# A transformer on one core: the second layer norm's standardisation on GpSimd in place of VectorE

## The chip, the cores and the metric

The kernel runs on one core of a Trainium2 chip. The metric is the device time of one execution in microseconds, the median of several runs. The engines are TensorE (PE in the profile; PEld is its weight load), VectorE (DVE), ScalarE (ACT), GpSimd (POOL) and SyncE (SP, which issues the transfers here).

## The reference

Sixteen sequences of 512 tokens with 128 features go through a modulated (adaptive layer norm) block: an attention part, which is a whole transformer of four layers, and then a mixture of eight experts. The change is in the transformer. One of its layers, cut to what matters:

```python
xn = layer_norm(x, ln1_w[i], ln1_b[i])
x = x + mha(xn, mask, ...)            # 16 heads of 8 features, causal, with ALiBi slopes
xn = layer_norm(x, ln2_w[i], ln2_b[i])
h = gelu(xn @ ffn1_w[i].T + ffn1_b[i])
x = x + (h @ ffn2_w[i].T + ffn2_b[i])
```

with `layer_norm(x, w, b) = (x - mean) * rsqrt(var + 1e-5) * w + b`. The standardisation is the part `(x - mean) * rsqrt(var + 1e-5)`; the weight and the bias of the norm are applied later, by ScalarE, when it copies the transposed result.

## The kernel before

Three programs run one after the other: modulation, the transformer (`transformer_program`, some 3.3 ms of the time) and the experts. The transformer handles one sequence in one layer as a *step*, NSTEP = 16 x 4 = 64 steps. It is a software pipeline, written out by hand as a straight line (`run` calls `body` for it = -3 to 64 on each engine): in one body, work of several steps runs side by side. A body with number n does the exponentials and the weighted values of step n, the score maxima of step n+1, the first layer norm and the projections q and k of step n+2 (v of n+1), and the end of step n-1: the output projection, the second layer norm and the feed-forward part. In 61 bodies all of these are active; the first three and the last ones lack some.

Each body has 16 stages s, and each engine goes through them in its own fixed order, held together by semaphores (`need`). What an engine issues is done in that order, so a wait holds everything behind it on that engine.

- TensorE: in each stage two groups of scores for the exponentials (line 308, into `scoresT`), the weighted values of two stages before (line 324, into `pv`), and *work tiles*: score tiles for the maxima (line 343) and the miscellaneous tiles of the list `MISC`, among them `ln2T` in stage 11 (the transposes of the standardised second norm, line 376), `ffn1_0` to `ffn1_3` in stage 12 (line 380) and `ffn2_0` to `ffn2_3` in stages 13 to 15 (line 385). The work tiles take turns in three PSUM banks (`work0` to `work2`); a tile waits until the one three places before has been read out of its bank (`bank_free`).
- VectorE reads the score tiles (`tensor_reduce`, line 529, into `nmax`), adds the residual (`x1`, line 561, stage 7) and takes the statistics of the second norm from it (lines 510 to 515, signalled by `var2`). At the head of stage 10, ahead of that stage's three reads, stands `standardise` (line 519): four instructions of 128x128 from `x1` into `xh2`.
- ScalarE takes the exponentials (line 418), copies tiles out of PSUM (`xnT2`, line 450, is the copy of `ln2T` with weight and bias), applies `Gelu` (line 457) and splits q and k into bfloat16 parts (`high_parts` line 464 behind stages 7 and 9, `middle_parts` line 469 behind stages 8 and 10).
- GpSimd masks each stage's exponentials (a one-element addition in `words`, line 628, which holds the wait, and `affine_select`, line 630), makes the parts that are left over (`rest` in stages 7 and 9, line 615; `low` in stages 8 and 10, line 620), and in stage 8 the power -1/2 of the second norm's variance (`rs2`, line 657) and the sum `x1b` of `x1` and the feed-forward bias (line 659). The first norm's standardisation is done here already (line 643, stages 0 to 3).
- SyncE stores the parts when `low` is done, and refills the stacks of q and k, which the score tiles of the next body read.

`standardise` before:

```python
for b in range(TB):
    last = nc.vector.tensor_scalar(dst[:, b, :], src[:, b, :], mv[:, b, 0:1], rs[:, b:b + 1], ALU.subtract, ALU.mult)
last.then_inc(done, 1)
```

Of the kernel before, what the change touches and what calls it, by code (L numbers as in the profile page):

```python
# [21 lines left out]
ALU = mybir.AluOpType  # L22
# [65 lines left out]
def transformer_program(nc, NB, L, T, io):  # L88
    TB = T // P
# [3 lines left out]
    with ExitStack() as ctx:  # L93
        def sb(name, shape, dt=F32):
            return ctx.enter_context(nc.sbuf_tensor(name, shape, dt))
# [4 lines left out]
        def sem(name):  # L100
            return ctx.enter_context(nc.semaphore(name))
# [19 lines left out]
        mv2 = sb("mv2", [P, TB, 2])  # L121
        rs2 = sb("rs2", [P, TB])
        xh2 = sb("xh2", [P, TB, D])
        nhalf = sb("nhalf", [P, TB])
# [15 lines left out]
        x1 = sb("x1", [P, TB, D])  # L140
# [20 lines left out]
        ready = {n: sem(n + "_ready") for n in names}  # L161
        read = {n: sem(n + "_read") for n in names}
        per_step = {n: 1 for n in names} | {"score": NSCORE}
        var1, xh1_done = sem("var1"), sem("xh1_done")
        var2, pow2, xh2_done = sem("var2"), sem("pow2"), sem("xh2_done")
        bias_scaled = sem("bias_scaled")
        high_done, rest1, mid_done, low_done = sem("high_done"), sem("rest1"), sem("mid_done"), sem("low_done")
        nm_done = sems("nm_parts_done")
# [5 lines left out]
        def at(k, u, off):  # L174

            return 2 * k + (u + off)

        def active(k, u, off):
            return not isinstance(k, int) or 0 <= 2 * k + u + off < NSTEP

        def need(eng, s, per, n, c):

            v = n * per + c if per != 1 else n + c
            if not isinstance(v, int) or v > 0:
                eng.wait_ge(s, v)

        def need2(eng, s, per, k, u, off, back=0):

            v = k + ((u + off) // 2 + 1 - back)
            v = v * per  # L190
            if not isinstance(v, int) or v > 0:
                eng.wait_ge(s, v)
# [17 lines left out]
        def run(eng, body):  # L210

            for it in range(-3, NSTEP + 1):
                body(it // 2, it % 2)
# [280 lines left out]
        def _(dve):  # L494
# [7 lines left out]
            for p in range(2):  # L502
                for r in range(QUADS):
                    c = 24 + r % 3
                    last = nc.vector.memset(Vp[p][:, :, 4 * r:4 * r + 4, c:c + 1], 1.0)
                last.then_inc(vp_init, 1)

            def stats(src, st, mv, done):
                for b in range(TB):
                    nc.vector.bn_stats(st[:, b, :], src[:, b, :])  # L510
                dve.drain()
                for b in range(TB):
                    nc.vector.bn_aggr(mv[:, b, :], st[:, b, :])
                dve.drain()
                nc.vector.tensor_scalar(mv[:, :, 1], mv[:, :, 1], EPS, None, ALU.add).then_inc(done, 1)

            def standardise(src, mv, rs, dst, done):
                for b in range(TB):
                    last = nc.vector.tensor_scalar(dst[:, b, :], src[:, b, :], mv[:, b, 0:1], rs[:, b:b + 1], ALU.subtract, ALU.mult)  # L519
                last.then_inc(done, 1)  # L520

            def work(k, u, w):
                name, off, t = WORK[w]
                n, p, src = at(k, u, off), (u + off) % 2, W[w % BANKS]
# [52 lines left out]
            def body(k, u):  # L577
                w = 0
                for s in range(16):
                    if s == 12 and active(k, u, 3):  # L580
                        p = (u + 3) % 2
                        need2(dve, x_ln_in[p], 16, k, u, 3)
                        need(dve, xh1_done, 1, at(k, u, 3), 0)
                        stats(x_ln[p], st1, mv1, var1)
                    if s == 10 and active(k, u, -1):
                        n = at(k, u, -1)
                        need(dve, pow2, 1, n, 1)
                        need(dve, ready["ln2T"], 1, n, 0)
                        standardise(x1, mv2, rs2, xh2, xh2_done)
                    for _ in range(len(SCORES[s]) + len(MISC.get(s, []))):  # L590
                        if active(k, u, WORK[w][1]):
                            work(k, u, w)
                        w += 1
                    if s in (8, 15) and active(k, u, 1):


                        n, g = at(k, u, 1), s // 15
                        dve.drain()
                        need(dve, ready[f"mT{g}"], 1, n, 0)
                        nc.vector.tensor_copy(nm_p[g][:, 0, :, :], nmax[:, 8 * g:8 * g + 8, :])  # L600
                        dve.drain()
                        nc.vector.tensor_tensor(nm_p[g][:, 1, :, :], nmax[:, 8 * g:8 * g + 8, :], nm_p[g][:, 0, :, :],
                                                ALU.subtract).then_inc(nm_done[g], 1)

            run(dve, body)

        @block.gpsimd
        def _(pool):
            nc.gpsimd.memset(word[:, :], 0.0)

            def rest(k, u, i):

                n = at(k, u, 2)
                need(pool, high_done, 2, n, i + 1)
                nc.gpsimd.tensor_tensor(qk_r[:, i, :], qk32[:, i, :], parts[:, i, 2 * i, :], ALU.subtract).then_inc(rest1, 1)

            def low(k, u, i):
                n = at(k, u, 2)
                need(pool, mid_done, 2, n, i + 1)
                nc.gpsimd.tensor_tensor(parts[:, i, 2 - 2 * i, :], qk_r[:, i, :], parts[:, i, 1, :], ALU.subtract).then_inc(low_done, 2)  # L620

            def body(k, u):
                for s in range(16):
                    if active(k, u, 0):
                        n, j = at(k, u, 0), s % 4

                        need(pool, exp_done, 32, n, 2 * s + 2)
                        nc.gpsimd.tensor_tensor(word[:, 1 + s:2 + s], word[:, 0:1], word[:, 0:1], ALU.add)  # L628
                        blk = PT[:, j, :, 0:P]
                        nc.gpsimd.affine_select(out=blk, in_=blk, pattern=[[0, 4], [1, P]], compare_op=ALU.is_ge, fill=0.0,  # L630
                                                base=0, channel_multiplier=-1).then_inc(masked, 1)
                    if s == 0 and active(k, u, 2):
                        n, p = at(k, u, 2), u % 2
                        need(pool, var1, 1, n, 1)
                        need(pool, ready["ln1T"], 1, n, 0)
                        nc.gpsimd.tensor_tensor(rs1[:, :], mv1[:, :, 1], nhalf[:, :], ALU.pow)
                        pool.drain()
                        need2(pool, wqk_in[p], 16, k, u, 2)
                        need(pool, read["q"], 1, n, 0)
                        nc.gpsimd.tensor_tensor(bqk_s[:, :], wqk[p][:, 2 * D + 2:2 * D + 3], qscale[:, :], ALU.mult).then_inc(bias_scaled, 1)  # L640
                    if s < TB and active(k, u, 2):

                        last = nc.gpsimd.tensor_scalar(xh1[:, s, :], x_ln[u % 2][:, s, :], mv1[:, s, 0:1], rs1[:, s:s + 1], ALU.subtract, ALU.mult)  # L643
                        if s == TB - 1:
                            last.then_inc(xh1_done, 1)
                    if s == 4 and active(k, u, -1):
                        n, p = at(k, u, -1), (u - 1) % 2
                        need2(pool, x_res_in[p], 16, k, u, -1)
                        need2(pool, wof_in[p], 16, k, u, -1)
                        need(pool, read["proj"], 1, n, 0)  # L650
                        nc.gpsimd.tensor_tensor(xb[:, :, :], x_res[p][:, :, :], wof[p][:, D:2 * D].unsqueeze(1).to_broadcast([P, TB, D]),
                                                ALU.add).then_inc(xb_done, 1)
                    if s == 8 and active(k, u, -1):
                        n, p = at(k, u, -1), (u - 1) % 2
                        need(pool, var2, 1, n, 1)
                        need(pool, xh2_done, 1, n, 0)
                        nc.gpsimd.tensor_tensor(rs2[:, :], mv2[:, :, 1], nhalf[:, :], ALU.pow).then_inc(pow2, 1)  # L657
                        need(pool, read["ffn2_3"], 1, n, 0)
                        nc.gpsimd.tensor_tensor(x1b[:, :, :], x1[:, :, :], wof[p][:, 10 * D:11 * D].unsqueeze(1).to_broadcast([P, TB, D]),
                                                ALU.add).then_inc(x1b_done, 1)  # L660
                    if active(k, u, 2):
                        if s in (7, 9):
                            rest(k, u, s // 9)
                        if s in (8, 10):
                            low(k, u, s // 10)

            run(pool, body)


# [620 lines left out]
```

## Time and profile before

| | |
|---|---|
| median of 3 runs | 4059.33 us (4057.58 to 4060.58) |
| the profiled execution | 4056.38 us, span 4054.7 us |
| mean granted TensorE clock | 0.954 of full speed |
| TensorE busy | 3541.7 us, 87% |
| VectorE busy | 2918.2 us, 72% |
| ScalarE busy | 2258.5 us, 56% |
| GpSimd busy | 1657.6 us, 41% |

The span goes from the first to the last instruction. Busy shares are averages over the three programs. An engine that waits inside an instruction for something that the profile does not name is shown as busy.

### The profile page before, as it was taken

What the parts mean: (1) busy time and instruction counts of PE and PEld (TensorE: products, weight loads), DVE (VectorE), ACT (ScalarE), POOL (GpSimd) and SP (SyncE); (2) the same over time, 40 slices, a digit from 0 to 9 for tenths busy, and PEclk for the clock granted to TensorE, in tenths of its full rate; (3) what the DMA queues carried; (4) which work ended last, traced back from release to release, by engine and by line L of the source; (5) the groups of instructions that cost most, each with busy time, mean ns of one, the idle gap of its engine ahead of it and who ended that gap; (6) DMA issues with size and microseconds to landing.
All of it is one profiled execution on the core that took longest, in us unless ns stands there. A gap on an engine that the chain in (4) does not pass through costs nothing. (4 is left out here: it accounts for less than half of the span.)

```text
span 4054.7 us, 85065 instructions
## 1 busy us (share of the span) xinstructions
PE 3541.7 (87%) x30724; PEld 2175.6 (54%) x30724; DVE 2918.2 (72%) x7352; ACT 2258.5 (56%) x3443; POOL 1657.6 (41%) x2965
## 2 busy tenths in 40 slices
PE   0589989898998989899999899998989899599999
PEld 0255555555555555555555555555555555377776
DVE  5477777777777777777777777777777776277776
ACT  0256666666666666666666666666666666333333
POOL 3344444444444444444444444444444443111110
PEclk9999999999999999999999999999999999799999
DMA  5333333333333333333333333333333332111110
GB/s 157 81 82 84 84 84 84 84 84 84 76 80 81 81 79 84 84 84 84 83 82 80 79 82 84 84 84 84 84 84 84 76 79 60 51 32 32 31 31 19
DMA packets 181344, 309.27 MB, mean 76 GB/s; under 512 B 32904, under 2 KB 130576, under 8 KB 168096
## 3 DMA queue, kind: packets, MB, share of 16 engines
q1 hardware_dynamic: 180960, 304.23, 33.6%
q8 instruction: 232, 3.80, 0.4%
q14 instruction: 152, 1.25, 0.1%
HBM read 224.39 MB, written 75.55 MB: 74 GB/s over the span
## 5 line engine op out<-in xcount | busy, mean ns | idle before, releaser
L529 DVE TENSOR_REDUCE nmax<-work 128x1 f32<-128x384 f32 (+3 forms) x2816 | 1705.1, 637 | 699.0 <-PE work L343 682.5
L418 ACT ACTIVATE probsT<-scoresT 128x1024 f32<-128x1024 f32 (+3 forms) x2048 | 1377.8, 705 | 993.7 <-PE scoresT L308 989.5
L343 PE MATMUL work<-k_stack,q_stack 128*128 128x128 bf16 (+3 forms) x7168 | 1038.6, 249 | 316.3 <-DVE nmax L529 257.4
L343 PEld LDWEIGHTS work<-k_stack,q_stack 128*128 128x128 bf16 (+1 forms) x7168 | 498.6, 98 | 1008.5 <-DVE nmax L529 514.8
L308 PE MATMUL scoresT<-q_stack,k_stack 111*128 111x128 bf16 (+3 forms) x7168 | 939.3, 250 | 11.6 <-DMA q_stack<-nmT 8.9
L628 POOL TENSOR_TENSOR words<-words 1x1 f32<-1x1 f32 x1024 | 188.6, 184 | 1753.4 <-ACT probsT L418 1745.3
L324 PE MATMUL pv<-probsT,v_padded 128*32 128x512 f32 (+3 forms) x8192 | 809.9, 469 | 0.3 <-POOL probsT L630 0.2
L308 PEld LDWEIGHTS scoresT<-q_stack,k_stack 111*128 111x128 bf16 (+1 forms) x7168 | 582.4, 101 | 205.8 <-issue 94.8
L630 POOL TENSOR_SCALAR_AFFINE_SELECT probsT<-probsT 128x512 f32<-128x512 f32 x1024 | 641.7, 627 | 0.0
L519 DVE TENSOR_SCALAR xh<-x,mv,rs 128x128 f32<-128x128 f32 x256 | 311.3, 1275 | 4.0 <-POOL rs L657 4.0
L385 PE MATMUL work<-w_of,hT 128*128 128x128 f32 x2048 | 284.6, 282 | 20.3 <-ACT hT L457 20.0
L957 PEld LDWEIGHTS expert_ps<-w_e,hidden 128*128 128x128 f32 x2048 | 242.7, 192 | 71.0 <-ACT hidden L1037 32.0
L324 PEld LDWEIGHTS pv<-probsT,v_padded 128*32 128x32 f32 x8192 | 164.7, 110 | 208.8 <-issue 148.8
L385 PEld LDWEIGHTS work<-w_of,hT 128*128 128x128 f32 x2048 | 248.5, 192 | 36.6 <-issue 30.2
L380 PE MATMUL work<-xnT,w_of 128*128 128x512 f32 x512 | 264.6, 620 | 2.3 <-ACT xnT L450 1.0
L957 PE MATMUL expert_ps<-w_e,hidden 128*128 128x128 f32 x2048 | 250.6, 277 | 4.9 <-ACT hidden L1037 3.5
L949 PE MATMUL hidden_ps<-h2T,w_e 128*128 128x512 f32 x512 | 243.9, 604 | 0.0
L1037 ACT ACTIVATE hidden<-hidden_ps,b_e 128x512 f32<-128x512 f32 x256 | 159.5, 682 | 150.7 <-PE hidden_ps L949 150.7
L457 ACT ACTIVATE hT<-work,w_of 128x512 f32<-128x512 f32 x256 | 170.4, 686 | 65.5 <-PE work L380 64.4
L643 POOL TENSOR_SCALAR xh<-x_ln,mv,rs 128x128 f32<-128x128 f32 x256 | 201.8, 788 | 0.1
L1161 DVE SCALAR_TENSOR_TENSOR acc<-expert_ps,gates,acc 128x128 f32<-128x128 f32 x448 | 125.9, 343 | 91.1 <-PE expert_ps L957 86.9
L1195 POOL TENSOR_TENSOR rs_e<-mv_e,nhalf_e 128x4 f32<-128x4 f32 x16 | 18.0, 1123 | 395.3 <-DVE mv_e L1057 395.3
(125 smaller groups left out, 3329.2 us busy)
## 6 DMA issues: line engine op xcount, KB each, us to landing
parts_dram<-parts SPq DMA_DIRECT2D x128, 384.0 KB, 2.8
w_of<-wof_dram SPq DMA_DIRECT2D x64, 707.0 KB, 9.0
q_stack<-parts_dram SPq DMA_DIRECT2D x128, 192.0 KB
k_stack<-parts_dram SPq DMA_DIRECT2D x128, 192.0 KB
x_ln<-residual_stream SPq DMA_DIRECT2D x64, 256.0 KB, 7.4
q_stack<-parts_dram SPq DMA_DIRECT2D x128, 128.0 KB
k_stack<-parts_dram SPq DMA_DIRECT2D x128, 128.0 KB
x_res<-residual_stream SPq DMA_DIRECT2D x64, 256.0 KB, 7.3
```

What stands on the lines that cost most here:

```text
L308: last = nc.tensor.matmul(ST[v][:, a, q0 - j * P:q1 - j * P], KS[p][0:rows, h, j * P:(j + 1) * P], QS[p][0:rows, h, q0:q1], start=True, st ...
L324: last = nc.tensor.matmul(PV[32 * a:32 * a + 32, j * P:T], Vp[p][:, j, 4 * r + a, :], PT[:, j, a, 0:T - j * P], start=(s in (0, 12)), stop ...
L343: last = nc.tensor.matmul(out[:, m * width + k0:m * width + k1], QS[p][0:rows, h, i * P:(i + 1) * P], KS[p][0:rows, h, k0:k1], start=True, ...
L380: last = nc.tensor.matmul(out[:, :], wof[p][:, (2 + c) * D:(3 + c) * D], xnT2[:, :], start=True, stop=True)
L385: last = nc.tensor.matmul(out[:, 0:P], hT[:, c, b * P:(b + 1) * P], wof[p][:, (6 + c) * D:(7 + c) * D], start=(c == 0), stop=(c == 3))
L418: nc.scalar.activation(PT[:, j, 2 * v:2 * v + 2, 0:width], ST[v][:, :, 0:width], ACT.Exp).then_inc(exp_done, 1)
L519: last = nc.vector.tensor_scalar(dst[:, b, :], src[:, b, :], mv[:, b, 0:1], rs[:, b:b + 1], ALU.subtract, ALU.mult)
L529: nc.vector.tensor_reduce(nmax[:, h:h + len(heads), i], src[:, 0:len(heads) * (i + 1) * P].rearrange("p (h c) -> p h c", h=len(heads)), AX ...
L630: nc.gpsimd.affine_select(out=blk, in_=blk, pattern=[[0, 4], [1, P]], compare_op=ALU.is_ge, fill=0.0, base=0, channel_multiplier=-1).then_ ...
L643: last = nc.gpsimd.tensor_scalar(xh1[:, s, :], x_ln[u % 2][:, s, :], mv1[:, s, 0:1], rs1[:, s:s + 1], ALU.subtract, ALU.mult)
L949: last = nc.tensor.matmul(hp[e % 2][:, c, :], w1[:, e, c * P:(c + 1) * P], h2T[u][:, :], start=True, stop=True)
L957: last = nc.tensor.matmul(op[e % 2][:, t, :], hs[e % 2][:, c, t * P:(t + 1) * P], w2[:, e, c, :], start=(c == 0), stop=(c == EH - 1))
```

## The change

The four instructions of `standardise` go from VectorE to GpSimd. GpSimd does two of them in stage 8, behind the power and a drain, and two in stage 9, each time ahead of `low` or `rest` of that stage. The semaphore `pow2` is gone. GpSimd waits for the `ln2T` of the step before (which has read `xh2`) where VectorE did. `x1b` moves from stage 8 to stage 11.

```diff
-            def standardise(src, mv, rs, dst, done):
-                for b in range(TB):
-                    last = nc.vector.tensor_scalar(dst[:, b, :], src[:, b, :], mv[:, b, 0:1], rs[:, b:b + 1], ALU.subtract, ALU.mult)
-                last.then_inc(done, 1)
-
...
-                    if s == 10 and active(k, u, -1):
-                        n = at(k, u, -1)
-                        need(dve, pow2, 1, n, 1)
-                        need(dve, ready["ln2T"], 1, n, 0)
-                        standardise(x1, mv2, rs2, xh2, xh2_done)
...
                     if s == 8 and active(k, u, -1):
                         n, p = at(k, u, -1), (u - 1) % 2
                         need(pool, var2, 1, n, 1)
-                        need(pool, xh2_done, 1, n, 0)
-                        nc.gpsimd.tensor_tensor(rs2[:, :], mv2[:, :, 1], nhalf[:, :], ALU.pow).then_inc(pow2, 1)
+                        need(pool, ready["ln2T"], 1, n, 0)
+                        nc.gpsimd.tensor_tensor(rs2[:, :], mv2[:, :, 1], nhalf[:, :], ALU.pow)
+                        pool.drain()
+                    if s in (8, 9) and active(k, u, -1):
+                        for b in (2 * (s - 8), 2 * (s - 8) + 1):
+                            last = nc.gpsimd.tensor_scalar(xh2[:, b, :], x1[:, b, :], mv2[:, b, 0:1], rs2[:, b:b + 1], ALU.subtract, ALU.mult)
+                        if s == 9:
+                            last.then_inc(xh2_done, 1)
+                    if s == 11 and active(k, u, -1):
+                        n, p = at(k, u, -1), (u - 1) % 2
                         need(pool, read["ffn2_3"], 1, n, 0)
                         nc.gpsimd.tensor_tensor(x1b[:, :, :], x1[:, :, :], wof[p][:, 10 * D:11 * D].unsqueeze(1).to_broadcast([P, TB, D]),
                                                 ALU.add).then_inc(x1b_done, 1)
```

## Rows read from the trace of the kernel before

**Rows 1.** Waits of the whole span: engine, line, releaser; us in total, times, longest.

```profile
PE work L343 <- DVE nmax L529: 257.4, 82, 4.1
```

**Rows 2.** Timeline of PE, one step: start us, us, line, operation, [idle before].

```profile
2014.61 0.28 PE L308 MATMUL scoresT<-q_stack,k_stack 111*128 111x128 bf16 x2
2018.94 0.40 PE L343 MATMUL work<-k_stack,q_stack 96*128 96x384 bf16 x2 [4.05 <-DVE nmax L529]
2019.28 0.81 PE L376 MATMUL work<-ident,xh 128*128 128x128 f32 x4
...
2027.02 0.40 PE L343 MATMUL work<-k_stack,q_stack 96*128 96x128 bf16 x4 [0.62 <-ACT hT L457]
...
2039.36 0.62 PE L343 MATMUL work<-k_stack,q_stack 128*128 128x128 bf16 x8
```

**Rows 3.** Timeline of VectorE, the same step.

```profile
2013.43 4.98 DVE L519 TENSOR_SCALAR xh<-x,mv,rs 128x128 f32<-128x128 f32 x4
```

**Rows 4.** Instructions on the tile `xh`: duration ns min/median/max, first and last start.

```profile
L643 POOL TENSOR_SCALAR xh<-x_ln,mv,rs x256: 782/786/800, 108.4 to 3347.3; 128x128 f32<-128x128 f32 x128
...
L519 DVE TENSOR_SCALAR xh<-x,mv,rs x256: 332/924/2672, 247.6 to 3489.2; 128x128 f32<-128x128 f32 x128
```

**Rows 5.** Timeline of GpSimd, the same step.

```profile
2010.87 1.02 POOL L657 TENSOR_TENSOR rs<-mv,nhalf 128x4 f32<-128x4 f32 x1
...
2013.10 1.16 POOL L620 TENSOR_TENSOR parts<-qk_rest,parts 128x512 bf16<-128x512 f32 x1
2014.23 0.18 POOL L628 TENSOR_TENSOR words<-words 1x1 f32<-1x1 f32 x1
...
2014.97 1.14 POOL L615 TENSOR_TENSOR qk_rest<-qk,parts 128x512 f32<-128x512 f32 x1
```

**Rows 6.** Timeline of VectorE and of PE, an earlier step.

```profile
1806.50 4.01 DVE L519 TENSOR_SCALAR xh<-x,mv,rs 128x128 f32<-128x128 f32 x4
...
1811.04 0.39 PE L343 MATMUL work<-k_stack,q_stack 96*128 96x384 bf16 x2 [3.08 <-DVE nmax L529]
```

**Rows 7.** Timeline of GpSimd: the power in four of the steps.

```profile
245.04 1.02 POOL L657 TENSOR_TENSOR rs<-mv,nhalf 128x4 f32<-128x4 f32 x1
...
1803.94 1.02 POOL L657 TENSOR_TENSOR rs<-mv,nhalf 128x4 f32<-128x4 f32 x1
...
1854.75 1.02 POOL L657 TENSOR_TENSOR rs<-mv,nhalf 128x4 f32<-128x4 f32 x1
...
3361.51 1.02 POOL L657 TENSOR_TENSOR rs<-mv,nhalf 128x4 f32<-128x4 f32 x1
```

**Rows 8.** Stretches: us, busy us of each engine, granted TensorE clock, DMA share, GB/s.

```profile
core 0: us, PE busy (x) PEld busy (x) DVE busy (x) ACT busy (x) POOL busy (x), PEclk, DMA share, GB/s
2014.90:2022.90 8.00, 3.96 (x24) 1.83 (x25) 6.10 (x9) 2.06 (x4) 3.87 (x7) 0.79 0.34 111
3415.90:3419.90 4.00, 2.69 (x28) 1.46 (x27) 3.17 (x8) 1.44 (x3) 1.20 (x3) 1.00 0.03 6
3457.60:3463.00 5.40, 2.87 (x15) 1.17 (x16) 2.38 (x3) 1.42 (x3) 2.04 (x5) 0.72 0.01 3
```

**Rows 9.** Timeline of GpSimd behind the first norm's power.

```profile
2043.59 0.19 POOL L640 TENSOR_TENSOR bqk_s<-w_qk,qscale 128x1 f32<-128x1 f32 x1 [0.20 <-issue]
```

**Rows 10.** Timeline of ScalarE, the main step.

```profile
2016.15 0.63 ACT L469 ACTIVATE parts<-qk_rest 128x512 bf16<-128x512 f32 x1 [1.97 <-POOL qk_rest L615]
2016.68 0.37 ACT L418 ACTIVATE probsT<-scoresT 128x256 f32<-128x256 f32 x1
...
2020.13 0.78 ACT L450 ACTIVATE xnT<-work,w_of 128x512 f32<-128x512 f32 x1 [0.21 <-PE work L376]
2023.02 1.94 ACT L418 ACTIVATE probsT<-scoresT 128x1024 f32<-128x1024 f32 x2 [2.11 <-PE scoresT L308]
...
2026.27 1.27 ACT L457 ACTIVATE hT<-work,w_of 128x512 f32<-128x512 f32 x2
```

**Rows 11.** Timeline of VectorE, the last step.

```profile
3487.44 2.05 DVE L519 TENSOR_SCALAR xh<-x,mv,rs 128x128 f32<-128x128 f32 x4 [1.13 <-POOL rs L657]
```

**Rows 12.** A stretch of the main step, columns as in rows 8.

```profile
2030.00:2031.00 1.00, 0.94 (x8) 0.97 (x9) 0.49 (x1) 1.00 (x1) 0.00 (x0) 1.00 0.01 1
```

More of the change, by code:

```diff
@@ L164, in transformer_program @@
         var1, xh1_done = sem("var1"), sem("xh1_done")
-        var2, pow2, xh2_done = sem("var2"), sem("pow2"), sem("xh2_done")
+        var2, xh2_done = sem("var2"), sem("xh2_done")
         bias_scaled = sem("bias_scaled")
```

## The prediction

> **What bounds the kernel now.** I read the table of waits first. TensorE (PE) stands idle 257.4 us before score matmuls that wait for VectorE's maxima, in waits of up to 4.1 us [rows 1]; the bulk is one wait of about four microseconds in each of some 60 nearly equal steps. The timeline of PE over one step shows where: PE's last work ends at about 2014.89, and the next score tile starts at 2018.94 after 4.05 us of waiting for the reduction `nmax` (line 529); the next wait in size, 0.62 us for the `Gelu`, stands eight microseconds further on [rows 2]. The reader should then look at VectorE in that gap: it runs the four instructions of `standardise` (line 519) as one block of 4.98 us, from 2013.43 to 2018.41 [rows 3]. `standardise` stands ahead of the three reads of stage 10 in VectorE's queue, so the PSUM banks that PE needs come free only behind it. PE's stall is VectorE's block, seen one bank later.
>
> The block is dearer than its work. The shortest of those instructions takes 332 ns, the median 924, the longest 2672; GpSimd's own standardisation of the same shape (line 643, first layer norm) takes 782 to 800 ns [rows 4]. During the block GpSimd runs its own work nearly without a break [rows 5]. By row, VectorE's instruction is stretched by GpSimd's and not the other way round: four times 332 ns would be 1.33 us, and 3.65 us of the 4.98 are waiting. The Trainium skill (SBUF — State Buffer, "Who interferes with whom") says that a VectorE instruction using both port pairs and a GpSimd instruction exclude each other for a whole instruction; the trace agrees with that as far as the stretch goes. [...]
>
> One step proves the price. In the step of 1806.50 the block took 4.01 us in place of 4.98, and PE's wait there was 3.08 us in place of 4.05 [rows 6]. From the `pow` of that step to the next it is 50.81 us [rows 7], where the main step needs 51.71 to the next one; the mean over 60 steps is (3361.51 - 245.04)/60 = 51.94 us [rows 7]. So time taken from this block comes off the step about one for one.
>
> The wait costs something again behind itself. From 2014.90 to 2022.90 the mean granted clock is 0.79 [rows 8]: after the gap TensorE falls from 2.4 GHz to 1.2, and (1 - 0.79) x 8 us = 1.7 us of full-speed time is lost, at the most, per step.
>
> **The change, part by part.** VectorE loses four instructions, 4.98 us, and the wait for `pow2`. The waits on `ln2T` that GpSimd takes over are for the step before and long fulfilled. With the block gone, VectorE comes to the reads of stage 10 at 2013.43 [rows 3], over a microsecond before PE asks for the bank, and the 4.05 us wait is gone. What is late next is the transposes `ln2T`, which need `xh2`, and whatever GpSimd does later than before.
>
> GpSimd's new order, laid on the main step's times: `pow` at 2010.87, 1.02 us [rows 5], to 2011.89. Then the drain: at the same pattern in the first layer norm the gap behind `pow` is 0.20 us [rows 9]; between 0 and 0.20 I take 0.20. Two standardising instructions at 0.79 [rows 4], to 2013.67. `low(0)`, 1.13 from its start to the next [rows 5], to 2014.80. The word and the mask of stage 9, 0.74 from start to start [rows 5], to 2015.54. Two more standardising instructions, 1.58, to 2017.12: `xh2` is done. Then `rest(1)`, 1.14 [rows 5], to 2018.26; before it ended at 2014.97 + 1.14 = 2016.11. So `xh2` is ready 1.3 us earlier than before (2018.41), but `rest(1)` is 2.15 us later. `x1b`, which filled the 1.21 us between the end of `pow` and `low(0)` [rows 5], moves to stage 11, behind that stage's mask; its reader, the sum behind `ffn2_0`, comes two stages later, behind all four `Gelu`s. Its cost is put at nothing under that cover; bare it would be 1.21 us a step.
>
> On PE: the score tile runs at 2014.89, and `ln2T` waits from about 2015.3 to 2017.15, a gap of 1.8 us where it was 4.05. But ScalarE (ACT) has its own order: `middle_parts(1)` waits for `rest(1)`, and behind it stand the two exponentials of stage 11, `xnT2`, and the exponentials of stage 12. Before, it started at 2016.15, 0.04 after `rest(1)` [rows 10]; now at 2018.30. Then 0.53 to the next start, 0.37 for each of the two exponentials, 0.78 for `xnT2` [rows 10], so the exponentials of stage 12 start at about 2020.3. From there to the first `Gelu` it was 2026.27 - 2023.02 = 3.25 us, table load included [rows 10]; now it starts at 2023.57, 2.70 us earlier. PE's own wait at 2027.02 is for just this `Gelu` [rows 2], so the rest of the step moves with it: the main step becomes 51.71 - 2.70 = 49.01 us, and against the mean of 51.94 a step saves 2.93.
>
> The clock is the term that no row fixes. A gap of 1.31 us in a late step left it at 1.00 (2.69 busy of 4.0 us) and one of 2.53 us brought it down (mean 0.72 over 5.4 us) [rows 8]. The gap of 1.8 is nearer to the first. If it falls, the loss is between 0 (hidden behind ACT, which then sets the pace) and 1.7 us; I take 0.8, half of it. Identical steps show different lengths here, so the fall would not come in every step: I put it at a fifth of them, 0.16 us per step. The saving is 2.77 us.
>
> It holds for the 61 steps in which all groups of work are active. At the end, without scores to cover it, the standardisation lies bare: there VectorE took 2.05 us [rows 11], GpSimd will take 0.20 + 4 x 0.79 = 3.36, a loss of 1.3. Two steps before it have no `rest` or `low`, and by the same sums gain about nothing.
>
> Sum: 61 x 2.77 - 1.3 = 168 us. The profiled execution took 4056.4 us (span 4054.7), 3 us under the median of the runs; 4056.4 - 168 = 3888, as a median about 3890 us, 4.2% faster.
>
> The transfers. `low(1)`, which releases SyncE's store of the parts and then the refills of the stacks, ends about 2.1 us later. Before, these transfers had died down by 2030 to 2031 (DMA share 0.01) [rows 12], and the tiles that need them start at 2039.36 [rows 2]. That is 8 us of slack; later by 2.1 and needed 2.9 sooner leaves 3. They cost nothing; with the cover gone, each microsecond beyond would cost one per step, 61 us.
>
> **Rivals.**
> *The clock falls in every step.* For it speaks the 2.53 us row, against it the 1.31 us row. Time: at 0.8 us, 61 x (2.93 - 0.8) - 1.3 = 129 us saved, 3930; at 1.7 us, 74 saved, 3985. Chance 0.14.
> *ACT isn't held by `rest(1)`*, because ACT's short instructions overlap more than I add up, and the transposes alone set the end. `ln2T` would be about 2.1 us earlier and all of the clock's 1.7 us returned: 61 x 3.8 = 232 us, about 3830. The order of ACT's queue speaks against it. Chance 0.07.
> *GpSimd becomes the bound, slower than before.* The place is the same chain: four instructions that `rest(1)` and ACT wait for. The deciding point is 0.79 + 2.93/4 = 1.52 us for each. At the mean that VectorE's instruction has now, 4.98/4 = 1.25, the step still gains 2.93 - 1.84 = 1.1 us, 3992. If VectorE held GpSimd up as GpSimd holds VectorE up, at the longest row's 2.67 us each, a step would lose 4.6 us and the time be about 4340. The Trainium skill (GPSIMD Engine Reference, "Engine selection") gives elementwise work to VectorE and not to GpSimd, which speaks for this rival. The trace agrees on the bare durations, 332 against 782 ns [rows 4], but in this stretch VectorE pays 1.25 us. The narrow 782 to 800 ns, over 256 instructions beside a busy VectorE, speak against it. Chance of slower 0.04.
> *The wait only moves*: transfers or another queue eat all of it, 4050 to 4065. Chance 0.02.
>
> **How the numbers follow.** The forecast, 3850 to 3925, has 0.73. With the clock's rival up to 3940 and the nearer part of the other the range 3840 to 3940 leaves out two in ten. 0.2%, 8 us, is about what a measurement of this kernel can tell from no change. Faster 0.94, within 0.02, slower 0.04.
>
> **What would show it.** Line 519's kind of instruction on GpSimd at about 0.79 us; PE's wait for `nmax` of 4.05 us gone from the waits, and in its place a wait of `ln2T` for GpSimd's `xh2` of about 1.8; ACT's `middle_parts` waiting some 4 us for `rest`; steps of 49 us; the granted clock at 1.00 behind the gap. The prediction is wrong if the new instructions take over 1 us, if the clock still falls, or if PE has a new wait in the stretch after the `Gelu`, such as for the stacks.

## The result

The changed kernel takes 3916.07 us (median of 4 runs, 3915.08 to 3924.5) and the kernel before 4059.86 us beside it: a ratio of 0.9651, 95% interval 0.9635 to 0.9668. It is 143.8 us faster; 168 were forecast. The predicted 3890 us is 26 us under the measured time, inside the range of 3840 to 3940.

The wait of [rows 1] is gone from its place. In its stead the table of waits over the whole span of the changed kernel has these rows (engine, line, releaser; us in total, times, longest):

```profile
ACT parts L469 <- POOL qk_rest L605: 252.7, 65, 4.4
...
PE work L376 <- POOL xh L651: 133.9, 64, 7.0
```

TensorE now waits for GpSimd's `xh2`, about 2 us a step, and ScalarE waits some 4 us a step for `rest`. The view of the instructions on the tile `xh` shows how long the new ones take (duration ns min/median/max, first and last start):

```profile
L651 POOL TENSOR_SCALAR xh<-x,mv,rs x256: 782/787/799, 248.6 to 3348.3; 128x128 f32<-128x128 f32 x128
```

They take what the first norm's take [rows 4]; VectorE does not stretch them. The timeline of one step of the changed kernel, GpSimd first, then PE, then ScalarE, is the chain that the prediction laid out:

```profile
1980.77 1.02 POOL L647 TENSOR_TENSOR rs<-mv,nhalf 128x4 f32<-128x4 f32 x1
1981.97 1.58 POOL L651 TENSOR_SCALAR xh<-x,mv,rs 128x128 f32<-128x128 f32 x2 [0.18 <-issue]
...
1985.42 1.56 POOL L651 TENSOR_SCALAR xh<-x,mv,rs 128x128 f32<-128x128 f32 x2
1986.96 1.15 POOL L605 TENSOR_TENSOR qk_rest<-qk,parts 128x512 f32<-128x512 f32 x1
```

```profile
1987.13 0.63 PE L376 MATMUL work<-ident,xh 128*128 128x128 f32 x4 [2.01 <-POOL xh L651]
```

```profile
1988.15 0.63 ACT L469 ACTIVATE parts<-qk_rest 128x512 bf16<-128x512 f32 x1 [4.07 <-POOL qk_rest L605]
...
1993.49 0.69 ACT L457 ACTIVATE hT<-work,w_of 128x512 f32<-128x512 f32 x1
```

From the start of the power to the end of `xh2` it is 6.2 us (forecast 6.25), from the power to the start of ScalarE's middle parts 7.38 (forecast 7.43), from there to the first `Gelu` 5.34 (forecast 5.27). So far all is as worked out, and in the last step, where nothing covers the standardisation, it takes 3.13 us against 2.05 [rows 11], about what was put down for it. What differs is the clock. Three neighbouring steps, as stretches of the columns of [rows 8]:

```profile
1881.32:1932.11 50.79, 48.07 (x437) 28.64 (x435) 34.63 (x86) 32.29 (x50) 27.59 (x51) 0.93 0.38 84
1932.11:1980.77 48.66, 45.39 (x437) 27.46 (x435) 34.78 (x86) 32.17 (x50) 27.54 (x50) 1.00 0.40 88
1980.77:2029.80 49.03, 46.55 (x437) 27.80 (x435) 34.70 (x86) 32.30 (x50) 27.61 (x51) 0.97 0.39 87
```

The step with the clock at 1.00 throughout lasts 48.66 us, 0.35 less than the 49.01 of the forecast. But only 9 of 60 steps are of that kind. In 39 the granted clock is at half over a part of the 16 us behind the power (mean 0.89 there), and they take 49.42 us on the mean; in 12 (mean 0.79 there) 50.75. Over 60 steps the mean is 49.58 us against 51.94 before [rows 7]: 61 x 2.36 = 144 us, the gain within the scatter of the runs (the two profiled executions, 4056.38 and 3915.81 us, lie 140.6 apart).

### The profile page after: what moved, and what is told of

Same layout as the page of the kernel before. It is cut to its first block and busy times, and to the rows that moved or that the text cites. A ratio compares the mean times of both kernels' runs of the same rounds, so it can differ in the third digit from the quotient of the medians.

```text
span 3914.1 us, 85066 instructions
## 1 busy us (share of the span) xinstructions
PE 3524.4 (90%) x30724; PEld 2168.0 (55%) x30724; DVE 2650.3 (68%) x7096; ACT 2247.4 (57%) x3443; POOL 1857.5 (47%) x3221
## 3 DMA queue, kind: packets, MB, share of 16 engines
q14 instruction: 152, 1.25, 0.1%
## 5 line engine op out<-in xcount | busy, mean ns | idle before, releaser
L324 PE MATMUL pv<-probsT,v_padded 128*32 128x512 f32 (+3 forms) x8192 | 791.9, 460 | 0.3 <-POOL probsT L620 0.2
L380 PE MATMUL work<-xnT,w_of 128*128 128x512 f32 x512 | 282.3, 656 | 5.6 <-DVE nmax L524 4.6
L469 ACT ACTIVATE parts<-qk_rest 128x512 bf16<-128x512 f32 x128 | 81.3, 635 | 252.7 <-POOL qk_rest L605 252.7
L651 POOL TENSOR_SCALAR xh<-x,mv,rs 128x128 f32<-128x128 f32 x256 | 201.3, 789 | 11.7 <-issue 11.7
```

Of the source, the lines that this page charges most:

```text
L324: last = nc.tensor.matmul(PV[32 * a:32 * a + 32, j * P:T], Vp[p][:, j, 4 * r + a, :], PT[:, j, a, 0:T - j * P], start=(s in (0, 12)), stop ...
L380: last = nc.tensor.matmul(out[:, :], wof[p][:, (2 + c) * D:(3 + c) * D], xnT2[:, :], start=True, stop=True)
L651: last = nc.gpsimd.tensor_scalar(xh2[:, b, :], x1[:, b, :], mv2[:, b, 0:1], rs2[:, b:b + 1], ALU.subtract, ALU.mult)
```

## The experiments

Theory A says that the gain is VectorE's block taken out of PE's way, less what GpSimd's longer chain and the clock behind the 2.0 us gap give back. The ratios are to the kernel before on the same chip (4055.2 us for fill_gap, four_in_8, x1b_in_8 and early, 4057.35 for the other four).

**fill_gap: the gap filled with idle matmuls.** On the changed kernel:

```diff
                 elif name == "ln2T":
+                    for _ in range(14):
+                        nc.tensor.matmul(out[:, 0:P], ident[:, :], ident[:, :], start=True, stop=True)
                     need(pe, xh2_done, 1, n, 1)
```

> The changed kernel, with 14 idle matmuls (identity by identity, 128x128, float32) put on TensorE ahead of its wait for xh2, into the bank that the transposes overwrite. Theory A: the step is 49.58 us on the mean and 48.67 where the granted clock stays at 1.00, so the clock that falls behind the 2.0 us gap costs 0.91 us a step; with the gap filled the clock stays up, nearly every step is 48.7, and the time is 3916 - 61 x 0.91 = 3860 us (3850 to 3875). Rival B: the steps differ in length for another reason (transfers, the order of the exponentials) and the low clock is only seen beside it; then the steps keep their spread and the time stays at 3916 within 10 us, or rises if the matmuls overrun the gap.

Measured: 3889.15 us, ratio 0.9591 (0.9575 to 0.9607), the granted clock 1.00 behind every power, and nearly every step of the same length: the mean of 60 is 49.20 and most are 49.18 us. The spread of the steps goes with the clock, as A says. About half of the expected gain was missed, because the filling overran the gap of 2.01 us, as the PE timeline shows (the first row is the filling; each of the 14 matmuls leaves two records):

```profile
1037.55 3.34 PE L375 MATMUL work<-ident 128*128 128x128 f32 x28
1040.72 0.60 PE L378 MATMUL work<-ident,xh 128*128 128x128 f32 x4
```

**fill_gap_9: the same with 9 matmuls.**

> The gap filled with 9 idle matmuls in place of 14, which took 3.07 us in a gap of 2.0 and held every step at 49.18 us with the clock at 1.00. Theory A: nine take 3.07 x 9/14 = 1.97 us, fit the gap, and every step is the 48.67 us of the changed kernel's undisturbed steps: 3889 - 61 x 0.51 = 3858 us (3850 to 3866). Rival B: the fill costs something besides the overrun, or the clock falls again with less of it: 3880 or more.

Measured: 3857.94 us, ratio 0.9509 (0.9493 to 0.9525). The 3.07 us of the expectation come from a view that began behind the first of the 14 matmuls; all 14 take 3.34 us, and the nine take 2.23, a little more than the gap. The time came out as expected all the same: the mean step is 48.67 us with the clock at 1.00. Work that computes nothing makes the kernel 58 us faster than the changed one: that is the price of the clock, 0.92 us a step, where the forecast allowed 0.16.

**four_in_8: `xh2` sooner, `rest(1)` when it was.** On the changed kernel, GpSimd:

```diff
-                    if s in (8, 9) and active(k, u, -1):
-                        for b in (2 * (s - 8), 2 * (s - 8) + 1):
+                    if s == 8 and active(k, u, -1):
+                        for b in range(TB):
...
+                        if s == 9:
+                            low(k, u, 0)
                         if s in (7, 9):
                             rest(k, u, s // 9)
-                        if s in (8, 10):
-                            low(k, u, s // 10)
+                        if s == 10:
+                            low(k, u, 1)
```

> The changed kernel, with all four standardising instructions in stage 8 directly behind the power, and low(0) behind the mask of stage 9; rest(1) ends when it did. xh2 is ready 1.9 us sooner, so the wait of ln2T falls from 2.0 us to about 0.1. Theory A: ScalarE, which waits for rest(1), sets the end of the step, so a warm step stays at 48.7; TensorE's gap only moves to the scores of stage 12, which wait for the exponentials of stage 11, about 2 us, and the clock falls as often: 3916 within 20 us. Rival B: the transposes' wait sets the end; then a step loses 1.9 us and the clock's 0.9 with it, 3916 - 61 x 2.8 = 3745 (up to 3800 if the clock still falls).

Measured: 3904.73 us, ratio 0.9627 (0.9611 to 0.9643), not to be told from the change by the intervals. The wait for `xh2` is gone, the undisturbed step is still 48.66 to 48.67 us, the clock falls in 45 of 60 steps, and the gap stands one stage on, in this row of the PE timeline:

```profile
1991.04 1.06 PE L308 MATMUL scoresT<-q_stack,k_stack 111*128 111x128 bf16 x8 [2.00 <-ACT probsT L418]
```

ScalarE, held by `rest(1)` (4.06 us), sets the end of the step, not the transposes.

**x1b_in_8: `x1b` back in stage 8.** On the changed kernel, the sum of `x1b` stands behind the power again.

```diff
                         nc.gpsimd.tensor_tensor(rs2[:, :], mv2[:, :, 1], nhalf[:, :], ALU.pow)
                         pool.drain()
+                        need(pool, read["ffn2_3"], 1, n, 0)
+                        nc.gpsimd.tensor_tensor(x1b[:, :, :], ...).then_inc(x1b_done, 1)
...
-                    if s == 11 and active(k, u, -1):
```

> The changed kernel, with the sum x1b put back into stage 8 directly behind the power: GpSimd's chain to xh2 and rest(1) is 1.2 us later. Theory A: ScalarE starts its middle parts 1.2 us later and every step is that much longer, the gap ahead of ln2T is 3.2 us and the clock falls in every step: 3916 + 61 x (1.2 + 0.3 to 0.9) = 4010 to 4045. Rival B: GpSimd's chain has slack and the place of x1b does not matter: 3916 within 10 us.

Measured: 4017.0 us, ratio 0.9903 (0.9887 to 0.992). PE's wait for `xh2` is 3.24 us, ScalarE's for `rest(1)` 5.30, and the clock falls in every step. The mean step is 51.20 us. Of the 144 us of the changed kernel 38 are left here (4055.2 - 4017.0): the rest needs `x1b` out of GpSimd's chain.

**x1b_alone: only `x1b` moved, the standardisation left on VectorE.** On the kernel before:

```diff
                         nc.gpsimd.tensor_tensor(rs2[:, :], mv2[:, :, 1], nhalf[:, :], ALU.pow).then_inc(pow2, 1)
+                    if s == 11 and active(k, u, -1):
+                        n, p = at(k, u, -1), (u - 1) % 2
                         need(pool, read["ffn2_3"], 1, n, 0)
```

> The kernel before, with only x1b moved from stage 8 to stage 11; the standardisation stays on VectorE. Theory A: GpSimd's row of work beside VectorE's block ends about a microsecond sooner, the block takes 3 to 4.2 us in place of 4.98, and a step gains about as much: 4055 - 61 x 1 = 3995 (3950 to 4035). Rival B: the move of x1b carries the whole gain of the change (3916), or nothing of it (4055 within 8).

Measured: 3984.44 us, ratio 0.9822 (0.9805 to 0.9838). The timelines of VectorE and of PE in one step:

```profile
1773.46 4.02 DVE L519 TENSOR_SCALAR xh<-x,mv,rs 128x128 f32<-128x128 f32 x4
```

```profile
1778.01 0.61 PE L343 MATMUL work<-k_stack,q_stack 96*128 96x384 bf16 x2 [3.09 <-DVE nmax L529]
```

The block is 4.02 us in place of 4.98 and the wait 3.09 in place of 4.05. So the move of `x1b` by itself gives 73 us of 144, through VectorE's block, though in the prediction it was only cover. The standardisation moved without it gives 38 (x1b_in_8): the two are worth more together than the 111 us of their sum.

**narrow_rest: `rest` and `low`, GpSimd's longest work beside the block, nearly taken away.** On the kernel before (`qk_r` and `parts` set to zero at the start; most of `rest` and `low` is left out):

```diff
-                nc.gpsimd.tensor_tensor(qk_r[:, i, :], qk32[:, i, :], parts[:, i, 2 * i, :], ALU.subtract).then_inc(rest1, 1)
+                nc.gpsimd.tensor_tensor(qk_r[:, i, 0:8], qk32[:, i, 0:8], parts[:, i, 2 * i, 0:8], ALU.subtract).then_inc(rest1, 1)
...
-                nc.gpsimd.tensor_tensor(parts[:, i, 2 - 2 * i, :], qk_r[:, i, :], parts[:, i, 1, :], ALU.subtract).then_inc(low_done, 2)
+                nc.gpsimd.tensor_tensor(parts[:, i, 2 - 2 * i, 0:8], qk_r[:, i, 0:8], parts[:, i, 1, 0:8], ALU.subtract).then_inc(low_done, 2)
```

> The kernel before, with rest and low done on 8 of 512 columns only (most of that part of the computation is left out; the rest of the tiles is zero). VectorE's four standardising instructions are untouched. Theory A: their block is long because GpSimd works beside it; without that work it takes about 2.2 us in place of 4.98, as in the late steps that have no rest and low, TensorE's wait falls from 4.05 to about 1.3 us, and the time is 4055 - 61 x (2.7 to 4.2, the clock included) = 3800 to 3890. Rival B: the instruction is slow in itself (two scalars per partition): the block stays over 4 us and the time within 30 us of 4055.

Measured: 3759.44 us, ratio 0.9268 (0.9252 to 0.9283), more than was expected. VectorE and PE in a step, from their timelines:

```profile
1657.40 1.94 DVE L521 TENSOR_SCALAR xh<-x,mv,rs 128x128 f32<-128x128 f32 x4
```

```profile
1659.87 0.39 PE L343 MATMUL work<-k_stack,q_stack 96*128 96x384 bf16 x2 [1.01 <-DVE nmax L531]
```

The same four instructions take 1.94 us in place of 4.98 [rows 3], the wait falls to 1.01 us, and the clock stays at 1.00 in all steps (47.18 us on the mean). The block was long because of GpSimd. A part of this run's gain also comes from GpSimd and ScalarE having less to do, which it does not separate.

**early: power and standardisation sooner.** On the changed kernel, GpSimd's stages 7 to 9:

```diff
+                    if s == 7 and active(k, u, 2):
+                        rest(k, u, 0)
-                    if s == 8 and active(k, u, -1):
+                    if s == 7 and active(k, u, -1):
...
-                    if s in (8, 9) and active(k, u, -1):
-                        for b in (2 * (s - 8), 2 * (s - 8) + 1):
+                    if s in (7, 8) and active(k, u, -1):
+                        for b in (2 * (s - 7), 2 * (s - 7) + 1):
...
-                        if s in (7, 9):
-                            rest(k, u, s // 9)
-                        if s in (8, 10):
-                            low(k, u, s // 10)
+                        if s == 8:
+                            rest(k, u, 1)
+                        if s in (9, 10):
+                            low(k, u, s - 9)
```

> The changed kernel, with the power and two standardising instructions in stage 7 behind rest(0), where GpSimd idles for 2 us, the other two in stage 8, and rest(1) in stage 8 ahead of low(0), which moves to stage 9. Theory A: xh2 is done before TensorE asks for it, rest(1) ends some 3 us sooner, ScalarE's chain with it, and no gap of over 1 us is left, so the clock stays at 1.00: a step of 46.4 us (45.9 to 47.3), 3916 - 61 x 3.2 = 3722 us (3690 to 3775). Rival B: rest(1) and xh2 are not what the end of the step hangs on, or masks that come later hold the weighted values up: the step stays above 48 and the time above 3820.

Measured: 3846.86 us (3828.12 to 3855.07), ratio 0.9482 (0.9449 to 0.9516). Theory A's time is missed by 125 us. The numbers are those of rival B (the mean step is 48.36 us), but the reason is one that B did not name. The chain is early, as A says: PE does not wait for `xh2` at all. But the step is 47.87 us at a clock of 1.00, and 49.5 in the 17 of 60 steps where it falls, because a wait of the old kind has taken the place. The timelines of VectorE, of PE and of GpSimd in one step:

```profile
1030.58 2.44 DVE L515 TENSOR_SCALAR mv<-mv 128x4 f32<-128x4 f32 x1
```

```profile
1033.66 1.12 PE L380 MATMUL work<-xnT,w_of 128*128 128x512 f32 x2 [2.19 <-DVE nmax L524]
```

```profile
1030.40 0.62 POOL L620 TENSOR_SCALAR_AFFINE_SELECT probsT<-probsT 128x512 f32<-128x512 f32 x1
1031.00 1.25 POOL L646 TENSOR_TENSOR x1b<-x,w_of 128x512 f32<-128x512 f32 x1
1032.22 0.18 POOL L618 TENSOR_TENSOR words<-words 1x1 f32<-1x1 f32 x1
1032.36 0.62 POOL L620 TENSOR_SCALAR_AFFINE_SELECT probsT<-probsT 128x512 f32<-128x512 f32 x1
```

The VectorE instruction works on four elements per partition (the sum with epsilon of the first norm) and takes 0.17 us in the kernel before. Here it lasts until 1033.02, where GpSimd's unbroken row of work ends (1032.98). The maxima stand behind it, and PE behind them.

**early_x1b_12: the same, with `x1b` one stage later.**

```diff
-                    if s == 11 and active(k, u, -1):
+                    if s == 12 and active(k, u, -1):
```

> The kernel with the power and the standardisation early, with x1b moved on from stage 11 to stage 12. In the early kernel a step had a new wait of 2.19 us for a maximum, behind a VectorE instruction on 128x4 elements (the sum with epsilon of the first norm) that took 2.44 us in place of 0.17 while GpSimd ran low(1), a mask, x1b and a mask without a pause. Theory A: that instruction waits for a pause of GpSimd; with x1b out of the row the pause comes some 1.3 to 2 us sooner, it takes at most 0.6 us, the wait of TensorE goes, the clock stays up, and a step is 46.0 us (45.7 to 46.8): 3847 - 61 x (48.36 - 46.0) = 3703 (3690 to 3755). Rival B: the instruction is late for another reason, or the next wait stands just behind it: step above 47.3, time above 3780.

Measured: 3715.21 us (3712.59 to 3719.61), ratio 0.9155 (0.914 to 0.917). The small instruction takes 0.48 us, the wait of 2.19 us is gone (0.23 is left), the clock is at 1.00 in all 60 steps, and the mean step is 46.38 us. So that wait did hang on `x1b` in GpSimd's row. This version beats both kernels, by 8.5% and by some 5%.

## Why the prediction was right, point by point

- *PE's stall is VectorE's block.* Right. The block left VectorE and the 4.05 us wait went; x1b_alone shortened the block to 4.02 us and the wait to 3.09.
- *The block is stretched by GpSimd.* Right, and now shown by narrow_rest: 1.94 us for the same instructions.
- *GpSimd's chain.* Right within 0.1 us at each link. The first norm's instructions, which hardly vary in length, were the right row to price the new ones by.
- *ScalarE, held by `rest(1)`, sets the step.* Right: four_in_8 took PE's wait for `xh2` away and the undisturbed step did not move; x1b_in_8 made the chain 1.2 us later and the step was 1.6 us longer, the clock included.
- *The warm step.* 49.01 us forecast, 48.66 measured. In the undisturbed step that begins at 1932.11 ScalarE's timeline has the middle parts at 1939.48 and the first `Gelu` at 1944.47, 4.99 us, where 5.27 were put down. That is 0.28 of the 0.35 us: the two exponentials of stage 11 take 0.53 to the next start where 0.74 were put down, and `xnT2` 0.66 where it was 0.78, since each next one starts a little before the end of the one before. The sum itself also has a slip: its terms (0.53, two of 0.37, 0.78 and 3.25) make 5.30, which is 2 us of the whole.
- *The clock.* This is the term that was mis-sized: a fall in a fifth of the steps at 0.8 us, 0.16 us a step. Measured: in 51 of 60 steps, 0.92 us a step on the mean. By the prediction's own list, a clock that still falls is a sign that it is wrong. Two arguments were weak. One ranked the gap by its length, 1.8 nearer to 1.31 than to 2.53; it was 2.01, and length alone does not decide (3.08 us in x1b_alone left the clock at 1.00 in 7 of 60 steps, 2.19 in early left it in 43). The other took the different lengths of the steps as a sign that the fall would be rare, but in the kernel before the clock falls in all 60 steps. With 0.92 for 0.16 and 48.66 for 49.01, the saving of 2.77 becomes 51.94 - 48.66 - 0.92 = 2.36, the measured one. The two errors have opposite signs, 0.35 against 0.76 us a step: that the forecast missed by 26 us only is in part luck.
- *The rivals.* The one with the clock in every step came closest (3930 us at 0.8 us a step). GpSimd did not become a bound that costs the gain: what counts here is not 332 against 782 ns but 1.25 us of VectorE's queue against 0.79 of GpSimd's. The Trainium skill (GPSIMD Engine Reference, "Engine selection") gives elementwise work to VectorE; the measured ratio of 0.9651 goes the other way in this kernel. The transfers cost about nothing: TensorE's waits for transfers into the stacks are 32 us over the whole span, against 30 before.
- *Where `x1b` goes* was priced at nothing under its cover. In the changed kernel that held for the time: beside `x1b` the small VectorE instruction takes 0.95 us in the median step and up to 1.18 in place of 0.17, but TensorE's waits for maxima come to 5 us in all its steps together. Where GpSimd's row of work got denser (early) it cost a wait of 2.19 us a step. And the price left out what the move itself gives, 73 us by x1b_alone.

## What to carry to other kernels

When a VectorE instruction with both sides in SBUF is several times longer than its shortest record, look at what GpSimd does at that moment before moving anything: the cheapest cure may be to shift GpSimd's work (here `x1b` alone gave half of the gain), and every such shift must be checked against the next VectorE instruction of that kind, small ones too. When a gap of TensorE is shortened but not closed, price what is left with the clock behind it: here it fell in 17 to 60 of 60 steps behind gaps of 2.0 to 3.2 us. And follow the work that the new instructions push back: here the step's end hung on `rest(1)` for ScalarE, not on the tile that was moved.

## What the runs showed of the hardware

- A VectorE instruction beside GpSimd can wait for a whole row of GpSimd instructions: in early the one of 0.17 us took 2.44 and ended with the row, 0.04 us behind it. But it does not always wait for a pause. In a step of the changed kernel the same instruction ends at 1943.40, 0.03 us behind `x1b` (1943.37), though GpSimd goes on with its next instruction at 1943.34 (first VectorE, then GpSimd):

```profile
1942.24 1.16 DVE L515 TENSOR_SCALAR mv<-mv 128x4 f32<-128x4 f32 x1
```

```profile
1942.12 1.25 POOL L657 TENSOR_TENSOR x1b<-x,w_of 128x512 f32<-128x512 f32 x1
1943.34 0.18 POOL L618 TENSOR_TENSOR words<-words 1x1 f32<-1x1 f32 x1
```

What lets VectorE in at one place and not at another stays open. The Trainium skill (SBUF — State Buffer, "Who interferes with whom") says of a VectorE instruction in a mode with two ports and a GpSimd instruction that whoever issues first holds the shared ports for the whole instruction; the end behind `x1b` agrees with that, and the wait through the row in early goes beyond it. The other way round nothing was seen: GpSimd's standardising instructions kept to 782 to 812 ns in all runs that have them, though few VectorE instructions of that kind stand beside them.

- Filling TensorE's 2.0 us gap with matmuls whose results are thrown away was worth 58 us of 3916.
- The granted clock fell in all 60 steps of the kernel before (a gap of 4.05 us) and of x1b_in_8 (3.24), in 53 of x1b_alone (3.08), in 51 of the changed kernel (2.01) and 45 of four_in_8 (2.00), in 17 of early (2.19, at another place in the step), and in none of narrow_rest (1.0). The length of the gap alone does not order these, and what else decides was not tested.
